# Splitting row maxima with one subtraction, and transposing two token tiles' rows together

## The chip, the cores and the metric

The kernel runs on one core of a Trainium2 chip. The metric is the device time of one execution in microseconds. A core has five engines that run side by side and meet at semaphores: PE (TensorE, matmuls and transposes), DVE (VectorE), ACT (ScalarE), POOL (GpSimd) and SP, which here issues most of the DMA transfers.

## The reference

Two sequences of 512 tokens with 128 features pass three transformer blocks (16 heads of 8 features, a hidden layer of 512) and a fourth block without attention. What the change touches is the softmax of the three attention blocks:

```python
q = rope2d(q, positions)
k = rope2d(k, positions)
attn = jax.nn.softmax(jnp.einsum('bhnd,bhmd->bhnm', q, k) * scale, axis=-1)
o = jnp.einsum('bhnm,bhmd->bhnd', attn, v).transpose(0, 2, 1, 3).reshape(B, N, D)
```

The softmax subtracts each row's maximum before the exponential; the row's sum divides the product with v.

## The kernel before

There are six chains, one for each of three attention blocks and two sequences. Each chain's attention is worked off in two halves of 256 query tokens (`hc`, 12 in all), each half in four groups of four heads (`G`, 48 in all). The order of all work is one long list of letters, `ORDER_TEXT`, written out by hand; every engine's program runs through the same list and takes its own part of each item, so on each engine the items stay in the order of the list.

Scores are computed twice. MAX (letters `m`, `n`) multiplies 128 queries by all 512 keys into one of three `max_ps` banks, and DVE reduces it to one maximum per query (L1151). EXP (letter `E`) computes the transposed scores, keys by queries, into one of four `exp_ps` banks, and ACT takes the exponential (L974). For the maximum to be subtracted in the transposed scores, it has to enter that product: `q_stack` and `k_stack` hold queries and keys, split into three bf16 parts, in stacked rows, and some rows (`MAX_SLOTS`) hold the maximum on the query side and ones on the key side.

The way of a maximum is therefore long. When the eight reductions of a group are done (two token tiles, two halves of the heads, two pairs), SPLIT (letter `S`, on DVE, L1141 and L1142) turns them into two bf16 parts: a first reduction writes the negated maximum rounded to bf16 into the upper half words of `mx`, DVE waits for that result (`settle`), and a second reduction adds it to the maximum and negates, which is the rest. ROWS (letter `R`) then transposes the parts on PE, one transpose for each of two token tiles, 8 rows by 128 columns each (L834), into one `exp_ps` bank; ACT copies 8 rows of 256 columns to `mrows` (L986); SP sends them with one DMA into `q_stack` (L584). The group's first EXP on PE waits for that transfer (semaphore `rows_in_stack`, L671). MAX, EXP, ROWS and the dense products share the banks: PE may fill a bank when DVE (`max_read`) or ACT (`exp_read`) has read what was in it.

SP also issues the copies of the next chain's keys and queries into the stacks (L550), each when POOL has split one of the three parts, and weight loads behind some of the row transfers. POOL computes the rotations, the splits of queries and keys, normalizations and gates with operations on SBUF.

PV (L849) multiplies the exponentials with v. The dense products of the chain before (output projection, hidden layer) and of the chain after (queries, keys) stand between the scores in the list.

Of the kernel before, what the change touches and what calls it, by code (L numbers as in the profile page):

```python
# [52 lines left out]
MAX_BANKS = 3  # L53
EXP_BANKS = 4
RING_P = 16

# [303 lines left out]
def build(nc, ins, y):  # L362
    ctx = ExitStack()
    with ctx:
# [47 lines left out]
        var_eps = sb("var_eps", [P, 4, T])  # L412
        rstd = sb("rstd", [P, 4, T])
        half = sb("half", [P, 5])
        mx = sb("mx", [P, 2, 2, TH, HALVES, 2, 2])
        ones_rows = sb("ones_rows", [4, S], BF16)
        mrows = sb("mrows", [8, 2, HALF], BF16)
        ang, turns = hid_12[:, 0:2], hid_12[:, 2]

        def xhat(slot, t):  # L420
# [112 lines left out]
        def _(sp):  # L533
# [43 lines left out]
            for item in ORDER:  # L577
                name, k, h, c = item
                if name == "ROWS":
                    G = k  # L580
                    hc, g = G // GROUPS, G % GROUPS
                    b = (hc // 2) % NB
                    sp.wait_ge(*read_by_act(item))
                    sp.dma_start(q_stack[MAX_SLOTS, b, 2 * g:2 * g + 2, cols_of(hc % 2)], mrows[:, G % 2, :]).then_inc(rows_in_stack[G % 2], 16)  # L584
                    background(G)
                if name == "ZQ":
                    sp.wait_ge(*read_by_act(("EXP", 2 * (k - NB) + 1, HALF_BEATS - 1, 1)))
                    sp.dma_start(q_stack[MAX_SLOTS, k % NB], k_stack[ZERO_SLOTS, k % NB]).then_inc(stacked_q[k % NB], 16)
                if name == "DK":
                    if k < NB and c == 0:  # L590
                        sp.wait_ge(k_zero[k], 1)
                        sp.wait_ge(ones_tile_set, 1)
                        sp.dma_start(k_stack[MAX_SLOTS, k], ones_rows[:, :].unsqueeze(1).to_broadcast([4, PAIRS, S])).then_inc(ones_set[k], 16)
                    stack(k, 0, c, k_stack, PARTS_K, split_k, SPLIT_K_NO, stacked_k)
                if name == "DQ":
                    if c == 0 and k == 1:
                        sp.wait_ge(q_zero[k], 1)
                    if k > 0:
                        stack(k, 1, c, q_stack, PARTS_Q, split_q, SPLIT_Q_NO, stacked_q)
                if name == "POS":  # L600
                    sp.dma_start(freq[:, :], ins["freq"]).then_inc(pos_in, 16)
                    sp.dma_start(pos_i[:, :, :], ins["pos"]).then_inc(pos_in, 16)
                    sp.wait_ge(q_zero[0], 1)
                    for r in range(len(PARTS_Q)):
                        sp.wait_ge(first_split[1], PARTS_Q[r] + 1)
                        sp.dma_start(q_stack[r::SPREAD, 0, :, HALF:S], parts[:, 1, PARTS_Q[r], HALF:S]).then_inc(stacked_q[0], 16)
                if name == "W2F":
                    b = k % NB
                    sp.wait_ge(*read_by_dve((name, k, h, 0)))
                    sp.dma_start(y[b, cols_of(h)].rearrange("(t p) d -> p t d", p=P), x[:, b, tiles_of(h)[0]:tiles_of(h)[-1] + 1]).then_inc(y_out, 16)  # L610
# [4 lines left out]
        def _(pe):  # L615
# [186 lines left out]
            for item in ORDER:  # L802
                name, k, h, c = item
                if name == "EXP":
                    hc, n, j = k, h, c
                    G = GROUPS * hc + n // GROUP_BEATS
                    if n % GROUP_BEATS == 0 and j == 0:
                        pe.wait_ge(rows_in_stack[G % 2], 16 * (G // 2 + 1))
                    score_for_exp(hc, n, j, 0)
                    score_for_exp(hc, n, j, 1).then_inc(exp_full, 1)  # L810
                elif name == "MAX":
                    hc, m, j = k, h, c
                    q, b = hc // 2, (hc // 2) % NB
                    if m == 0 and hc % 2 == 0:
                        if q < NB:
                            pe.wait_ge(ones_set[b], 16)
                        pe.wait_ge(stacked_k[b], STACK_K * (q // NB + 1))
                        pe.wait_ge(*((stacked_q[b], q_rows_copied(q)) if q > 0 else (first_q, 16 * len(PARTS_Q))))
                    elif m == 0 and q == 0:
                        pe.wait_ge(stacked_q[b], q_rows_copied(q))  # L820
                    score_for_max(hc, m, j).then_inc(max_full, 1)
                    if item in BEFORE_EXP:
                        for filler in range(BESIDE_PRODUCTS):
                            product_beside((j if filler % 2 else 1 - j) if item in ACCOMPANIED else 0)
                elif name == "ROWS":

                    G = k
                    n = EXP_USE[item]
                    pe.wait_ge(max_split, G + 1)
                    take_exp(n)  # L830
                    out = exp_bank(n).bitcast(BF16)
                    for t in range(TH):
                        both_parts = mx[:, G % 2, 1, t].rearrange("p j part a -> p (j part a)").bitcast(BF16)[:, 1::2]
                        mm = pe.transpose(out[0:8, t * P:(t + 1) * P], both_parts, ident_bf[:, :])  # L834
                    mm.then_inc(exp_full, 1)
                elif name == "PV":

                    i = k
                    hc, g, k_tiles = i // QUADS, (i % QUADS) // 2, i % 2
                    q, b = hc // 2, (hc // 2) % NB  # L840
                    pe.wait_ge(*read_by_act(("EXP", hc, 2 * (i % QUADS) + 1, 1)))
                    if i % QUADS == 0:
                        pe.wait_ge(*read_by_act(("V", q, WHOLE, 0)))
                        if i > 0:
                            pe.wait_ge(quad_out, hc)
                    for of_two in range(2):
                        kt = TH * k_tiles + of_two
                        for j in range(4):
                            mm = pe.matmul(pv_ps[32 * j:32 * j + 32, cols_of(g // 2)], v_ones[:, b, kt, 4 * g + j, :], probs[:, (4 * i + j) % RING_P, cols_of(of_two)],  # L849
                                           start=(kt == 0 and g % 2 == 0), stop=(kt == T - 1 and g % 2 == 1))  # L850
                    mm.then_inc(quad_done, 1)
                else:
                    dense(item)
# [3 lines left out]
        def _(act):  # L857
# [106 lines left out]
            for item in ORDER:  # L964
# [16 lines left out]
                elif name == "ROWS":  # L981
                    G, n = k, EXP_USE[item]
                    act.wait_ge(exp_full, n + 1)
                    if G >= 2:
                        act.wait_ge(rows_in_stack[G % 2], 16 * (G // 2))
                    act.activation(mrows[:, G % 2, :], exp_bank(n)[0:8].bitcast(BF16)[:, 0:HALF], ACT.Copy).then_inc(exp_read, 1)  # L986
                else:
                    dense(item)

# [2 lines left out]
        def _(dve):  # L992
# [127 lines left out]
                        dve.wait_ge(max_read, FULL[n])  # L1120

            dve.memset(warm[:, :].bitcast(F32), 0.0).then_inc(first_tile_set, 1)
            dve.memset(mx[:, :, :, :, :, :, :], 0.0)
            dve.memset(half[:, 4:5], 0.0).then_inc(zeros_set, 1)
            dve.memset(half[:, 0:T], -0.5).then_inc(id_ready, 1)
            dve.memset(ones_rows[:, :], 1.0).then_inc(ones_tile_set, 1)
            dve.memset(v_ones[:, 0], 0.0).then_inc(v_set[0], 1)
            dve.wait_ge(v_set[0], 1)
            set_ones(dve, 0)
# [1 line left out]
            for item in ORDER:  # L1131
                name, k, h, c = item
                if name == "SPLIT":

                    G = k
                    upper = mx[:, G % 2, 1].rearrange("p t j part a -> p (t j) (part a)").bitcast(BF16)[:, :, 1::2]
                    for j in range(HALVES):
                        dve.wait_ge(*read_by_dve(("MAX", G // GROUPS, GROUP_BEATS * (G % GROUPS) + GROUP_BEATS - 1, j)))
                    if G >= 2:
                        dve.wait_ge(*read_by_act(("ROWS", G - 2, 0, 0)))  # L1140
                    settle(dve.tensor_reduce(upper[:, :, 2:4], mx[:, G % 2, 0, :, :, 1].rearrange("p t j a -> p (t j) a").unsqueeze(3), AX_X, ALU.max, negate=True))  # L1141
                    dve.tensor_reduce(mx[:, G % 2, 1, :, :, 0].rearrange("p t j a -> p (t j) a"), mx[:, G % 2, :, :, :, 1].rearrange("p both t j a -> p (t j) a both"),  # L1142
                                      AX_X, ALU.add, negate=True).then_inc(max_split, 1)
                elif name == "MAX":
                    hc, m, j = k, h, c
                    G, n = GROUPS * hc + m // GROUP_BEATS, MAX_USE[item]
                    pair, t = max_pair_of(m)
                    if G >= 2 and m % GROUP_BEATS == 0:
                        dve.wait_ge(max_split, G - 1)
                    dve.wait_ge(max_full, FULL[n])  # L1150
                    dve.tensor_reduce(mx[:, G % 2, 0, t, j, 1, pair % 2:pair % 2 + 1], max_bank(n), AX_X, ALU.max).then_inc(max_read, 1)  # L1151
                else:
                    dense(item)

# [265 lines left out]
```

## Time and profile before

| | |
|---|---|
| median of three runs | 373.02 us (370.99, 373.02, 373.16) |
| span of the profiled execution, first to last instruction | 369.9 us |
| PE, DVE, ACT, POOL busy | 97%, 88%, 85%, 51% of the span |
| granted clock of TensorE, mean | 0.995 |

The profile shows one execution. Its own time is known as its span; around it lies what the runs count besides, 3.1 us if it is measured against their median. Busy is the share of the span in which an engine had an instruction under way. PE's instructions are pipelined, so that a matmul which stands behind another counts as busy.

### The profile page before, as it was taken

Reading aid. Unit: us, or ns where it says so; the run is one execution under the profiler, and the core shown is the slowest. Engines: PE = TensorE matmul, PEld = TensorE weight load, DVE = VectorE, ACT = ScalarE, POOL = GpSimd, SP = SyncE. Lnnn points to the kernel's source line nnn. Section 1 sums busy time; section 2 is a strip of 40 time slices with the busy share of each in tenths; the row PEclk is TensorE's granted clock in tenths of the full one; section 3 lists DMA queues with packets and bytes.
Section 4 is the critical chain, followed back from the end, with each engine's and each line's share of the span. In section 5 each row is a group of like instructions: output and inputs, shape, how many; then the busy total and the mean of one; then the engine's idle time right before and its main releaser. Section 6 shows DMA issues by size and latency. Waiting matters only on the chain.

```text
span 369.9 us, 10416 instructions
## 1 busy us (share of the span) xinstructions
PE 359.4 (97%) x3703; PEld 204.8 (55%) x3704; DVE 323.8 (88%) x769; ACT 315.3 (85%) x632; POOL 186.8 (51%) x290
## 2 busy tenths in 40 slices
PE   8999999999999999999999999999999999999996
PEld 3635444446655555655457555565554564557875
DVE  6389999999999799898999999998999999973672
ACT  6304888999999899889999899999899999998874
POOL 5385899953595143771034792216780102023873
PEclk9989999999999999999999999999999999999999
DMA  7810427310015000014000033000041000000001
GB/s 244 224 41 18 119 82 193 102 45 17 6 31 144 3 2 6 2 45 132 4 0 3 3 90 86 4 2 7 1 133 43 2 4 4 2 4 2 1 3 57
DMA packets 17187, 17.64 MB, mean 48 GB/s; under 512 B 2460, under 2 KB 15454, under 8 KB 17120
## 3 DMA queue, kind: packets, MB, share of 16 engines
q1 hardware_dynamic: 15840, 16.19, 15.7%
q10 hardware_dynamic: 1296, 0.79, 0.9%
q8 instruction: 30, 0.49, 0.6%
q14 instruction: 21, 0.17, 0.2%
HBM read 6.62 MB, written 0.52 MB: 19 GB/s over the span
## 4 chain that ended last, share of the span: by engine, by line
PE 43%; POOL 3%; ACT 2%; issue 1%; DVE 1%; POOLq 0%; ACTq 0%
PE pv_ps L849 14%; PE max_ps L662 7%; PE exp_ps L671 7%; PE max_ps L795 4%; PE exp_ps L782 4%; PE exp_ps L717 1%; PE exp_ps L631 1%; POOL rstd L1171 1%; PE max_ps L631 1%; ACT probs L974 1%; PE exp_ps L834 1%; PE max_ps L652 1%; PE max_ps L753 1%; ACT hid L950 1%; PE exp_ps L760 0%
## 5 line engine op out<-in xcount | busy, mean ns | idle before, releaser
L1151 DVE TENSOR_REDUCE mx<-max_ps 128x1 f32<-128x512 f32 x384 | 240.9, 681 | 7.8 <-PE max_ps L662 6.3
L974 ACT ACTIVATE probs<-exp_ps 128x512 f32<-128x512 f32 x384 | 200.2, 604 | 15.9 <-PE exp_ps L671 14.6
L662 PE MATMUL max_ps<-k_stack,q_stack 64*128 64x512 bf16 x384 | 111.3, 384 | 2.6 <-issue 2.0
L849 PE MATMUL pv_ps<-probs,v_ones 128*32 128x256 f32 x1536 | 103.2, 385 | 0.1
L671 PE MATMUL exp_ps<-q_stack,k_stack 64*128 64x256 bf16 x768 | 98.4, 272 | 1.1 <-DMA q_stack<-mrows 1.1
L1170 POOL TENSOR_SCALAR var_eps<-mv 128x2 f32<-128x2 f32 (+2 forms) x33 | 6.4, 193 | 138.2 <-DVE mv L1008 137.2
L849 PEld LDWEIGHTS pv_ps<-probs,v_ones 128*32 128x32 f32 x1536 | 43.0, 109 | 31.9 <-issue 8.8
L671 PEld LDWEIGHTS exp_ps<-q_stack,k_stack 64*128 64x128 bf16 x768 | 41.9, 94 | 29.5 <-ACT probs L974 13.3
L662 PEld LDWEIGHTS max_ps<-k_stack,q_stack 64*128 64x128 bf16 x384 | 31.9, 93 | 46.2 <-DVE mx L1151 27.2
L782 PE MATMUL exp_ps<-hT,w 128*128 128x256 f32 x96 | 26.7, 397 | 0.1
L1171 POOL TENSOR_TENSOR rstd<-var_eps,half 128x2 f32<-128x2 f32 (+2 forms) x33 | 23.5, 713 | 2.7
L986 ACT ACTIVATE mrows<-exp_ps 8x256 bf16<-8x256 bf16 x48 | 17.2, 360 | 7.5 <-PE exp_ps L834 7.4
L950 ACT ACTIVATE hid<-exp_ps,vec 128x256 f32<-128x256 f32 x48 | 20.1, 475 | 1.6 <-PE exp_ps L782 1.2
L795 PE MATMUL max_ps<-wg,hid 128*128 128x128 f32 x160 | 21.1, 283 | 0.0
L795 PEld LDWEIGHTS max_ps<-wg,hid 128*128 128x128 f32 x160 | 19.0, 191 | 1.9 <-issue 1.7
L1244 POOL TENSOR_SCALAR xhat<-x,mv,rstd 128x128 f32<-128x128 f32 x22 | 18.3, 831 | 2.2
L782 PEld LDWEIGHTS exp_ps<-hT,w 128*128 128x128 f32 x96 | 16.1, 189 | 5.7 <-issue 2.0
L1289 POOL TENSOR_TENSOR work<-work,rot 128x256 f32<-128x256 f32 x16 | 11.4, 728 | 12.3 <-ACT work L921 12.1
L1005 DVE BATCH_NORM_STATS2 bst<-x 128x6 f32<-128x128 f32 x64 | 15.5, 282 | 0.6
L908 ACT ACTIVATE hT<-exp_ps,modv 128x256 f32<-128x256 f32 (+1 forms) x22 | 13.0, 595 | 2.1 <-PE exp_ps L717 2.0
L950 ACT ACT_TABLE_LOAD x11 | 14.1, 1283 | 0.7 <-PE exp_ps L782 0.6
L1117 DVE TENSOR_TENSOR x<-max_ps,xg 128x256 f32<-128x256 f32 (+1 forms) x21 | 8.6, 407 | 7.0 <-PE max_ps L795 6.7
(129 smaller groups left out, 480.9 us busy)
## 6 DMA issues: line engine op xcount, KB each, us to landing
k_stack<-parts SPq DMA_DIRECT2D x36, 128.0 KB, 2.7
q_stack<-parts SPq DMA_DIRECT2D x30, 128.0 KB
w<-in_w_dram SPq DMA_DIRECT2D x4, 448.0 KB, 3.7
w<-in_w_dram SPq DMA_DIRECT2D x4, 256.0 KB, 2.9
w<-in_ada_dram SPq DMA_DIRECT2D x1, 896.0 KB, 5.0
w<-in_rows_dram SPq DMA_DIRECT2D x1, 832.0 KB, 6.8
q_stack<-mrows SPq DMA_DIRECT2D x48, 4.0 KB
x<-in_x_dram SPq DMA_DIRECT2D x2, 256.0 KB, 3.4
```

Of the source, the lines that this page charges most:

```text
L662: return pe.matmul(max_bank(n), half(q_stack, b, pair, j)[:, t * P:(t + 1) * P], half(k_stack, b, pair, j), start=True, stop=True)
L671: return pe.matmul(exp_bank(e)[:, of_two * HALF:(of_two + 1) * HALF], half(k_stack, b, pair, j)[:, kt * P:(kt + 1) * P], half(q_stack, b, ...
L782: pe.matmul(exp_bank(n)[:, 0:len(tiles) * P], w1[:, c * P:(c + 1) * P], h_of(name, k, h)[:, cols], start=True, stop=True).then_inc(exp_ful ...
L795: mm = pe.matmul(max_bank(n)[:, tt * D:(tt + 1) * D], hid(k, j)[:, t * P:(t + 1) * P], w2[:, j * D:(j + 1) * D], start=(j == 0), stop=(j = ...
L849: mm = pe.matmul(pv_ps[32 * j:32 * j + 32, cols_of(g // 2)], v_ones[:, b, kt, 4 * g + j, :], probs[:, (4 * i + j) % RING_P, cols_of(of_two ...
L950: act.activation(hid(k, c)[:, cols], exp_bank(n)[:, 0:width], f, bias=bias).then_inc(exp_read, 1)
L974: act.activation(probs[:, tile % RING_P, :], exp_bank(e), ACT.Exp, scale=SCORE_SCALE[hc // 2 // NB]).then_inc(exp_read, 1)
L986: act.activation(mrows[:, G % 2, :], exp_bank(n)[0:8].bitcast(BF16)[:, 0:HALF], ACT.Copy).then_inc(exp_read, 1)
L1005: ins = dve.bn_stats(bst[:, b, t, :], x[:, b, t, :])
L1151: dve.tensor_reduce(mx[:, G % 2, 0, t, j, 1, pair % 2:pair % 2 + 1], max_bank(n), AX_X, ALU.max).then_inc(max_read, 1)
L1171: pool.tensor_tensor(rstd[:, slot, own], var_eps[:, slot, own], half[:, own], ALU.pow).then_inc(rstd_ready, 1)
L1244: pool.tensor_scalar(xhat(slot, t), x[:, b, t, :], mv[:, slot, t, 0:1], rstd[:, slot, t:t + 1], ALU.subtract, ALU.mult).then_inc(xhat_pool, 1)
```

## The change

SPLIT becomes a single subtraction on DVE: the upper half word of the fp32 maximum is itself a bf16 number, and the maximum minus that is the rest. Both parts keep the maximum's sign, so the key side holds minus ones (`minus_rows`) in place of ones. `mx` has three sets instead of two times two, and a group's first MAX reduction waits for the eviction of the group three before. ROWS is one transpose with 16 columns (two tiles, two halves, two parts, two pairs), ACT copies 16 rows of 128 columns, and SP sends two transfers, one for each token tile, each 8 rows of 128 columns. The EXP of the group waits for both.

```diff
-        mx = sb("mx", [P, 2, 2, TH, HALVES, 2, 2])
-        ones_rows = sb("ones_rows", [4, S], BF16)
-        mrows = sb("mrows", [8, 2, HALF], BF16)
+        mx = sb("mx", [P, MAX_SETS, TH, HALVES, 2, 2])
+        minus_rows = sb("minus_rows", [4, S], BF16)
+        mrows = sb("mrows", [16, 2, P], BF16)
...
-                    sp.dma_start(q_stack[MAX_SLOTS, b, 2 * g:2 * g + 2, cols_of(hc % 2)], mrows[:, G % 2, :]).then_inc(rows_in_stack[G % 2], 16)
+                    for t in range(TH):
+                        tile = TH * (hc % 2) + t
+                        sp.dma_start(q_stack[MAX_SLOTS, b, 2 * g:2 * g + 2, tile * P:(tile + 1) * P], mrows[8 * t:8 * t + 8, G % 2, :]).then_inc(rows_in_stack[G % 2], 16)
...
-                        pe.wait_ge(rows_in_stack[G % 2], 16 * (G // 2 + 1))
+                        pe.wait_ge(rows_in_stack[G % 2], 16 * TH * (G // 2 + 1))
...
-                    out = exp_bank(n).bitcast(BF16)
-                    for t in range(TH):
-                        both_parts = mx[:, G % 2, 1, t].rearrange("p j part a -> p (j part a)").bitcast(BF16)[:, 1::2]
-                        mm = pe.transpose(out[0:8, t * P:(t + 1) * P], both_parts, ident_bf[:, :])
-                    mm.then_inc(exp_full, 1)
+                    upper_halves = mx[:, G % MAX_SETS].rearrange("p t j part a -> p (t j part a)").bitcast(BF16)[:, 1::2]
+                    pe.transpose(exp_bank(n).bitcast(BF16)[0:16, 0:P], upper_halves, ident_bf[:, :]).then_inc(exp_full, 1)
...
-                    act.activation(mrows[:, G % 2, :], exp_bank(n)[0:8].bitcast(BF16)[:, 0:HALF], ACT.Copy).then_inc(exp_read, 1)
+                    act.activation(mrows[:, G % 2, :], exp_bank(n)[0:16].bitcast(BF16)[:, 0:P], ACT.Copy).then_inc(exp_read, 1)
...
-                    upper = mx[:, G % 2, 1].rearrange("p t j part a -> p (t j) (part a)").bitcast(BF16)[:, :, 1::2]
-                    for j in range(HALVES):
-                        dve.wait_ge(*read_by_dve(("MAX", G // GROUPS, GROUP_BEATS * (G % GROUPS) + GROUP_BEATS - 1, j)))
-                    if G >= 2:
-                        dve.wait_ge(*read_by_act(("ROWS", G - 2, 0, 0)))
-                    settle(dve.tensor_reduce(upper[:, :, 2:4], mx[:, G % 2, 0, :, :, 1].rearrange("p t j a -> p (t j) a").unsqueeze(3), AX_X, ALU.max, negate=True))
-                    dve.tensor_reduce(mx[:, G % 2, 1, :, :, 0].rearrange("p t j a -> p (t j) a"), mx[:, G % 2, :, :, :, 1].rearrange("p both t j a -> p (t j) a both"),
-                                      AX_X, ALU.add, negate=True).then_inc(max_split, 1)
+                    dve.wait_ge(max_read, max(FULL[MAX_USE["MAX", G // GROUPS, GROUP_BEATS * (G % GROUPS) + GROUP_BEATS - 1, j]] for j in range(HALVES)))
+                    words = mx[:, G % MAX_SETS].rearrange("p t j part a -> p (t j) part a")
+                    halves = words.bitcast(BF16)
+                    dve.tensor_tensor(halves[:, :, 1, 1::2], words[:, :, 0], halves[:, :, 0, 1::2], ALU.subtract).then_inc(max_split, 1)
...
-                    if G >= 2 and m % GROUP_BEATS == 0:
-                        dve.wait_ge(max_split, G - 1)
+                    if G >= MAX_SETS and m % GROUP_BEATS == 0 and n == min(MAX_USE["MAX", hc, m, jj] for jj in range(HALVES)):
+                        dve.wait_ge(*read_by_act(("ROWS", G - MAX_SETS, 0, 0)))
```

## Rows read from the trace of the kernel before

**Rows 1.** Head of the page: span, then busy us (share) and instructions.

```profile
span 369.9 us, 10416 instructions
PE 359.4 (97%) x3703; PEld 204.8 (55%) x3704; DVE 323.8 (88%) x769; ACT 315.3 (85%) x632; POOL 186.8 (51%) x290
```

**Rows 2.** Windows: length, busy PE, PEld, DVE, ACT, POOL, granted clock, DMA, GB/s.

```profile
20.00:75.00 55.00, 53.32 (x546) 24.39 (x542) 53.46 (x117) 38.61 (x80) 46.75 (x54) 0.98 0.34 90
75.00:333.00 258.00, 254.84 (x2812) 142.77 (x2808) 241.21 (x549) 241.38 (x479) 108.28 (x179) 1.00 0.11 30
```

**Rows 3.** Waits of PE: who waited for whom, us, times, longest.

```profile
PEld max_ps L662 <- DVE mx L1151: 27.2, 75, 0.8
PEld exp_ps L671 <- ACT probs L974: 13.3, 32, 0.8
PEld exp_ps L671 <- DMA q_stack<-mrows: 3.0, 6, 1.1
...
PE exp_ps L671 <- DMA q_stack<-mrows: 1.1, 2, 0.7
```

**Rows 4.** Groups by form: out<-in, shapes, count, busy us, mean ns, idle before.

```profile
L986 ACT ACTIVATE mrows<-exp_ps 8x256 bf16<-8x256 bf16 x48 | 17.2, 360 | 7.5 <-PE exp_ps L834 7.4
L950 ACT ACTIVATE hid<-exp_ps,vec 128x256 f32<-128x256 f32 x48 | 20.1, 475 | 1.6 <-PE exp_ps L782 1.2
L950 ACT ACTIVATE rot<-exp_ps,vec 128x128 f32<-128x128 f32 x16 | 4.8, 369 | 0.7 <-PE exp_ps L782 0.7
L834 PE MATMUL exp_ps<-ident_bf,mx 128*8 128x128 bf16 x96 | 13.0, 219 | 0.6 <-DVE mx L1142 0.3
L834 PEld LDWEIGHTS exp_ps<-ident_bf,mx 128*8 128x8 bf16 x96 | 5.7, 84 | 12.2 <-DVE mx L1142 5.3 <-issue 4.0
L1035 DVE TENSOR_TENSOR modv<-modv,vec 128x4 f32<-128x4 f32 x1 | 0.2, 161 | 0.0
```

**Rows 5.** Timeline of DVE around a split: start us, us, operation.

```profile
188.69 0.16 DVE L1141 TENSOR_REDUCE mx<-mx 128x8 bf16<-128x8 f32 x1
188.89 0.17 DVE L1142 TENSOR_REDUCE mx<-mx 128x8 f32<-128x16 f32 x1
188.98 0.35 DVE L1099 RECIPROCAL rden<-max_ps 128x32 f32<-128x32 f32 x1
```

**Rows 6.** Timelines of DVE and POOL around three two-input DVE operations.

```profile
18.31 0.54 DVE L1052 TENSOR_TENSOR modv<-modv,vec 128x24 f32<-128x24 f32 x1
...
18.14 0.67 POOL L1307 TENSOR_TENSOR parts<-work,parts 128x256 bf16<-128x256 f32 x1
...
355.37 0.37 DVE L1080 TENSOR_TENSOR work<-work,mask_words 128x128 f32<-128x128 f32 x1
...
355.14 0.46 POOL L1185 TENSOR_TENSOR xg<-xg,x 128x128 f32<-128x128 f32 x1
...
349.74 0.42 DVE L1080 TENSOR_TENSOR hT<-hT,mask_words 128x256 f32<-128x256 f32 x1
...
349.37 0.86 POOL L1244 TENSOR_SCALAR work<-x,mv,rstd 128x128 f32<-128x128 f32 x1
```

**Rows 7.** Timelines of DVE and POOL around two splits.

```profile
45.47 0.17 DVE L1141 TENSOR_REDUCE mx<-mx 128x8 bf16<-128x8 f32 x1
...
45.28 1.28 POOL L1187 TENSOR_TENSOR xg<-x,gate_b 128x512 f32<-128x512 f32 x1
...
267.69 0.17 DVE L1141 TENSOR_REDUCE mx<-mx 128x8 bf16<-128x8 f32 x1
...
267.55 0.73 POOL L1289 TENSOR_TENSOR work<-work,rot 128x256 f32<-128x256 f32 x1 [0.26 <-ACT work L921]
```

**Rows 8.** Timeline of SP: DMA issues at a chain's turn.

```profile
167.37 0.68 SPq L584 DMA_DIRECT2D q_stack<-mrows  x1
...
168.67 3.85 SPq L550 DMA_DIRECT2D q_stack<-parts  x6
```

**Rows 9.** Timeline of PE's weight loads: a group's first exponential scores.

```profile
75.54 0.16 PEld L671 LDWEIGHTS exp_ps<-q_stack,k_stack 64*128 64x128 bf16 x4 [0.17 <-DMA q_stack<-mrows]
```

More of the change, by code:

```diff
@@ L55 @@
 RING_P = 16
+MAX_SETS = 3
 MOD = 14
@@ L592, in _ @@
                         sp.wait_ge(ones_tile_set, 1)
-                        sp.dma_start(k_stack[MAX_SLOTS, k], ones_rows[:, :].unsqueeze(1).to_broadcast([4, PAIRS, S])).then_inc(ones_set[k], 16)
+                        sp.dma_start(k_stack[MAX_SLOTS, k], minus_rows[:, :].unsqueeze(1).to_broadcast([4, PAIRS, S])).then_inc(ones_set[k], 16)
                     stack(k, 0, c, k_stack, PARTS_K, split_k, SPLIT_K_NO, stacked_k)
@@ L984, in _ @@
                     if G >= 2:
-                        act.wait_ge(rows_in_stack[G % 2], 16 * (G // 2))
-                    act.activation(mrows[:, G % 2, :], exp_bank(n)[0:8].bitcast(BF16)[:, 0:HALF], ACT.Copy).then_inc(exp_read, 1)
+                        act.wait_ge(rows_in_stack[G % 2], 16 * TH * (G // 2))
+                    act.activation(mrows[:, G % 2, :], exp_bank(n)[0:16].bitcast(BF16)[:, 0:P], ACT.Copy).then_inc(exp_read, 1)
                 else:
@@ L1122, in _ @@
             dve.memset(warm[:, :].bitcast(F32), 0.0).then_inc(first_tile_set, 1)
-            dve.memset(mx[:, :, :, :, :, :, :], 0.0)
+            dve.memset(mx[:, :, :, :, :, :], 0.0)
             dve.memset(half[:, 4:5], 0.0).then_inc(zeros_set, 1)
             dve.memset(half[:, 0:T], -0.5).then_inc(id_ready, 1)
-            dve.memset(ones_rows[:, :], 1.0).then_inc(ones_tile_set, 1)
+            dve.memset(minus_rows[:, :], -1.0).then_inc(ones_tile_set, 1)
             dve.memset(v_ones[:, 0], 0.0).then_inc(v_set[0], 1)
@@ L1147, in _ @@
                     pair, t = max_pair_of(m)
-                    if G >= 2 and m % GROUP_BEATS == 0:
-                        dve.wait_ge(max_split, G - 1)
+                    if G >= MAX_SETS and m % GROUP_BEATS == 0 and n == min(MAX_USE["MAX", hc, m, jj] for jj in range(HALVES)):
+                        dve.wait_ge(*read_by_act(("ROWS", G - MAX_SETS, 0, 0)))
                     dve.wait_ge(max_full, FULL[n])
-                    dve.tensor_reduce(mx[:, G % 2, 0, t, j, 1, pair % 2:pair % 2 + 1], max_bank(n), AX_X, ALU.max).then_inc(max_read, 1)
+                    dve.tensor_reduce(mx[:, G % MAX_SETS, t, j, 0, pair % 2:pair % 2 + 1], max_bank(n), AX_X, ALU.max).then_inc(max_read, 1)
                 else:
```

## Prediction

> **What bounds the kernel now.** Read the busy line first [rows 1]: PE 97%, DVE 88%, ACT 85% of 369.9 us. PE's share is no measure of need, since a matmul counts as busy while it stands behind others; the waits show that [rows 3]: PE's weight loads waited 27.2 us for a max bank that DVE had not read and 13.3 us for an exp bank that ACT had not read. So the three engines run through a ring of seven PSUM banks, and whoever empties its banks last sets the pace. The busy times by stretch say who that is [rows 2]. From 20 to 75 us, the first 8 of the 48 groups, DVE is busy 53.46 of 55 us and ACT 38.61: DVE alone sets the pace. From 75 to 333 us, 40 groups, DVE is busy 241.21 and ACT 241.38 of 258: they are level, 6.5% idle each, and what is taken from one alone soon leaves the other last. Behind 333 us nothing of this change runs. A group lasts (55 + 258) / 48 = 6.5 us.
>
> **DVE, removed.** A split was two reductions with a wait for the first one's result. From the start of the first to that of the second are 0.20 us, from the second to what follows 0.09 us [rows 5]. One subtraction stands in their place. Its length is read from a subtraction-sized operation with two SBUF inputs and 4 elements, 161 ns [rows 4]; the reductions take 160 and 170 ns [rows 5], so the 0.09 us stay and the 0.20 us go: 48 x 0.20 = 9.6 us of DVE, 1.6 us in the first stretch and 8.0 us in the second. The DVE waits that go with it (for its own step, for the eviction two groups back) had nothing left to wait for. The new one, at a group's first maximum, asks for the eviction of three groups earlier, two group lengths or some 13 us back, and queued behind it is only that maximum itself: nothing.
>
> **DVE, added.** The subtraction reads two operands from SBUF, and both old reductions read one. What that means beside GpSimd is in [rows 6]. An addition of 24 elements, both inputs in SBUF, started at 18.31 us while GpSimd was in a two-input operation from 18.14 to 18.81, and took 0.54 us, until that operation was over; with 4 elements and no GpSimd beside it, 161 ns [rows 4]. At 355.37 us a product of 128 elements took 0.37 us, again until shortly after GpSimd's two-input operation (355.14 to 355.60) had ended. At 349.74 us a product of 256 elements ran 0.42 us beside a GpSimd operation with one tensor input (349.37 to 350.23), and ended before it: not held. So I price the new operation as held until the end of any two-input GpSimd operation that is under way. Laying the 48 split starts over GpSimd's operations, 14 start inside one; the first is the split at 45.47 us inside 45.28 to 46.56, the last that at 267.69 inside 267.55 to 268.28 [rows 7]. The remainders, 1.09 and 0.59 us for these two, add up to 6.8 us, 2.1 us of it in the first stretch. DVE works in order, so the next maximum waits too. Bounds: nothing (the trace shows the hold in two places, both outside the scores), and 8.9 us if one-input GpSimd operations hold as well, under which 8 more splits start.
> The Trainium skill, SBUF — State Buffer, section SBUF: two separate sides, has VectorE and GpSimd share one port pair under an exclusive lock, which a VectorE operation with two SBUF inputs needs against any GpSimd operation that reads SBUF, for the whole instruction. The two held cases agree with it, the one at 349.74 us does not. By that rule the bill would be the 8.9 us and the forecast 2 us higher.
>
> **ACT.** The eviction goes from 8 rows of 256 to 16 of 128. It took 360 ns [rows 4]; the nearest pair that differs in columns alone is the hidden layer's, 475 ns at 256 and 369 ns at 128, so 0.105 us less, 48 x 0.105 = 5.0 us, of which 4.2 us in the second stretch. Bounds: nothing, if the two-byte source is not paced by columns, and half of 360 ns, 8.6 us.
>
> **PE.** Two transposes of 219 ns kept PE busy 13.0 us / 48 = 0.27 us a group [rows 4]; one leaves 0.22, so 0.05 us, 2.4 us in all. The load of 8 columns takes 84 ns beside the matmul ahead of it; where two loads become one of 16, that is at most one load's time again, so the bounds are 0.05 us lost and 0.08 gained with a load saved.
>
> **The DMA, added.** Each group's rows now travel in two transfers, issued one after the other by SP. Six such issues in a row took 3.85 us, 0.64 us each [rows 8], so the second lands 0.64 us later than the single one did. ACT gives back 0.105 and PE 0.05 us, which leaves 0.48 us, or 0.28 us where the split itself was awaited. PE stands still where it already waits for the rows: 6 + 2 times, 4.1 us [rows 3]. One is at 75.54 us [rows 9]; queued behind it in PE are the scores for both the maxima and the exponentials. 8 x 0.48 = 3.8 us of new PE standstill; with eight more groups that come close, at half of it, 5.7 us; with the split's gain taken off, 8 x 0.28 = 2.2 us. SP has room, except where the next chain's copies queue: the rows at 167.37 us stand ahead of six query copies from 168.67 us on [rows 8], and these move by 0.64 us, once. How much reaches the end depends on how far PE is ahead. While it waits 27.2 us for DVE it is often ahead by a bank or two; I take 1.5 us of the 3.8.
>
> **The sum.** First stretch, DVE alone: -1.6 + 2.1 = +0.5 us. Second stretch: DVE -8.0 + 4.7 = -3.3, ACT -4.2, PE -2.0; all three links shorten by a like amount, -3.0 us. Late rows: +1.5 us. Together -1.0 us, so 369.9 - 1.0 = 368.9 us of span. The span is 3.1 us under the median of the runs, 373.02; with the same 3.1 us around it the forecast is 372.0 us. Without the hold the change would be a clear gain; the hold takes two thirds of what DVE saves.
>
> **The rivals.**
> *DVE is not held.* If the subtraction slips between GpSimd's operations, the first stretch gains 1.6 us and the second 4.2 (ACT then last) to 8.0 (DVE last). With 1.5 us of late rows that is -4.3 to -8.1 us, 364.9 to 368.7. For it: the held cases are few and outside the scores, and DVE has been the engine waited for longest. Against it: two of two cases beside two-input operations were held. 368 us, chance 0.22.
> *The rows come too late, and it tells.* The place is PE's first exponential score of a group, the price 5.7 us plus 0.64 us at the chain's turn. It decides once more than 2.5 us of that standstill reach the end, since the engines give back 0.5 - 3.0 = -2.5 us. If all of it passes, +3.8 us, 376.8. For it: PE feeds both other engines, so its standstill drains both rings at once, and the order leaves eight groups no room today. Against it: at the wait of 75.54 us PE lost 0.17 us only [rows 9], and up to three max banks stand full ahead of DVE. Chance 0.16.
> *ACT's copy does not shrink with columns.* Then the second stretch is ACT's, unchanged, and the others gain beside it: +0.5 - 0.5 + 1.5 = +1.5 us, 374.5. Chance 0.10, inside one per cent.
> *One-input GpSimd operations hold it too.* Eight more splits wait, 8.9 - 6.8 = 2.1 us: 374.1. For it: only one case in the trace speaks against it. Against it: that case, 0.42 us for 256 elements under an operation of 0.86 us [rows 6], shows no delay at all. Chance 0.12, inside one per cent.
>
> **Chances and range.** The forecast has the remaining 0.40. A measurement of this kernel can tell about 1% from no change, 3.7 us: under 369.3 or over 376.7. Faster takes most of the first rival and a little of the forecast, 0.24. Slower takes half of the second, where all of its standstill passes, and a little of the rest, 0.11. Same, 0.65. The range reaches to the first rival's 367 below; above, to 376.5, most of the late rows.
>
> **What would show it.** One DVE subtraction of about 160 ns a group in most groups and 0.3 to 1.2 us in a dozen, each ending just behind a GpSimd two-input operation; evictions near 255 ns; a transpose of 219 ns; 96 row transfers 0.64 us apart in pairs; PE's waits for rows up from 4.1 to 6 to 10 us; DVE's busy time down by about 3 us, not 9. The prediction is wrong in its main step if no subtraction is held (the time falls to 368 or less), and wrong the other way if the waits for rows pass 10 us and DVE and ACT both show new idle time behind them.

## The result and the profile after

The changed kernel takes 376.85 us (median of four runs, 375.50 to 378.16) beside 372.39 us for the kernel before in the same runs: a ratio of 1.0123, 95% interval 1.0080 to 1.0166. The forecast was 372.0 us, 1.0 us less than before; it is 4.9 us too low, outside its range, and had the wrong sign. The profiled execution's span went from 369.9 to 375.0 us.

Where a reading turns on it, medians are also given "at like clock", over the executions with a mean granted clock of TensorE of 0.995 or more: those of the kernel before at 0.991 or less took 1 to 3 us longer, and the traces show the lower of the two levels (1.2 GHz) for 3.4 us or more near 20 us, or not at all.

The head of the page of the changed kernel, span and busy us, answers to [rows 1]:

```profile
span 375.0 us, 10226 instructions
...
PE 358.9 (96%) x3656; PEld 201.0 (54%) x3656; DVE 323.3 (86%) x721; ACT 311.6 (83%) x632; POOL 186.6 (50%) x290
```

No engine is busy longer than before: PE 0.5, DVE 0.5 and ACT 3.7 us less. DVE's busy time includes the time for which the new subtraction is held (5.5 us, below). So the 5.1 us are time in which engines wait. The windows, with columns as in [rows 2], show the two stretches:

```profile
20.00:75.00 55.00, 52.15 (x515) 23.12 (x511) 52.62 (x102) 36.28 (x76) 46.41 (x53) 0.97 0.34 90
75.00:333.00 258.00, 251.53 (x2741) 137.88 (x2742) 238.66 (x505) 235.86 (x474) 105.93 (x176) 1.00 0.11 29
```

All three links have less busy time in the second window than in [rows 2] (DVE 241.21 to 238.66, ACT 241.38 to 235.86, PE 254.84 to 251.53). But a fixed window holds less of the list when the kernel is later, so the same work has to be compared. From DVE's 65th maximum to its last, the kernel before took 261.43 us, with PE, DVE and ACT busy 257.97, 246.57 and 244.85 us; the changed one took 264.15 us, with 257.60, 244.78 and 241.89 us. The links did shorten, by 0.4, 1.8 and 3.0 us where the forecast had 2.0, 3.3 and 4.2, and the stretch got 2.7 us longer. The waits of the changed kernel (who for whom, us, times, longest) answer to [rows 3]:

```profile
PEld max_ps L665 <- DVE mx L1147: 30.9, 87, 0.9
ACT probs L974 <- PE exp_ps L674: 22.3, 39, 3.0
PEld exp_ps L674 <- ACT probs L974: 14.0, 36, 0.8
...
DVE mx L1147 <- PE max_ps L665: 11.6, 24, 1.8
...
PEld exp_ps L674 <- DMA q_stack<-mrows: 7.3, 12, 1.2
...
PE exp_ps L674 <- DMA q_stack<-mrows: 3.0, 7, 0.8
```

Two lines of the kernel before that belong beside these:

```profile
ACT probs L974 <- PE exp_ps L671: 14.6, 30, 2.6
...
DVE mx L1151 <- PE max_ps L662: 6.3, 17, 1.2
```

Waits for rows went from 4.1 to 10.3 us, PE's waits for DVE went up too, and ACT and DVE stand idle longer behind PE. The two rows of waits for rows count some standstills twice: the matmuls' waits (PE) fall at the same moments as waits of the weight loads (PEld), before at 60.46 and 170.14 us. By the weight loads alone the standstill grew from 3.0 us at 6 places to 7.3 us at 12. The sums of both rows serve below only to compare kernels. The changed operations by form answer to [rows 4] and [rows 5]:

```profile
L986 ACT ACTIVATE mrows<-exp_ps 16x128 bf16<-16x128 bf16 x48 | 12.1, 254 | 7.1 <-PE exp_ps L835 7.0
L1139 DVE TENSOR_TENSOR mx<-mx 128x8 bf16<-128x8 f32 x48 | 13.7, 286 | 0.6
L835 PE MATMUL exp_ps<-ident_bf,mx 128*16 128x128 bf16 x48 | 10.5, 221 | 1.5 <-DVE mx L1139 1.2
L835 PEld LDWEIGHTS exp_ps<-ident_bf,mx 128*16 128x16 bf16 x48 | 4.1, 87 | 11.7 <-issue 5.4 <-DVE mx L1139 5.0
```

Each local price is near its forecast: eviction 254 ns for 255, transpose 221 for 219, one weight load for two. The subtraction has a minimum of 161 ns and a median of 177, but a mean of 286. Three of them on DVE's and POOL's timelines (start us, us), to be set beside [rows 6] and [rows 7]:

```profile
45.85 1.17 DVE L1139 TENSOR_TENSOR mx<-mx 128x8 bf16<-128x8 f32 x1
...
44.47 2.51 POOL L1183 TENSOR_TENSOR xg<-x,gate_b 128x512 f32<-128x512 f32 x2
...
63.36 0.43 DVE L1139 TENSOR_TENSOR mx<-mx 128x8 bf16<-128x8 f32 x1
...
63.15 0.62 POOL L1226 TENSOR_SCALAR hid<-hid 128x512 f32<-128x512 f32 x1
...
69.17 0.17 DVE L1139 TENSOR_TENSOR mx<-mx 128x8 bf16<-128x8 f32 x1
...
68.40 1.92 POOL L1223 TENSOR_SCALAR hid<-hid 128x512 f32<-128x512 f32 x1
```

The first ends 0.04 us after POOL's two-input operation (46.98). Thirteen of 48 were longer than a free one, 11 beside a two-input operation and 2 beside one with one tensor input, by 5.5 us together (7.7 us for the 13, 0.172 for each of the rest); the prediction had 14 and 6.8 us. The second was held by an operation with one tensor input; the third, under another such operation, was not.

Where the time came in shows when the start of the same PE instruction in both traces is subtracted. The lag is nearly flat for tens of us and grows at a few places (a choice of the larger steps, worked out from the two traces, us):

| start before | start after | lag, from to | what PE waited for there |
|---|---|---|---|
| 37.16 | 37.98 | 0.29, 0.82 | rows |
| 45.93 | 47.07 | 0.43, 1.14 | split held at 45.85 |
| 55.83 | 57.67 | 1.43, 1.84 | split held at 56.79 |
| 75.54 | 77.68 | 1.59, 2.14 | rows [rows 9] |
| 113.86 | 116.51 | 2.12, 2.66 | rows |
| 174.38 | 176.79 | 2.12, 2.41 | first maximum of a chain |
| 215.81 | 218.17 | 2.11, 2.36 | split held at 217.43 |
| 227.30 | 230.76 | 2.37, 3.46 | first maximum of a chain |
| 233.50 | 237.45 | 3.40, 3.94 | rows |
| 279.82 | 284.62 | 3.93, 4.80 | first maximum of a chain |
| 290.33 | 295.35 | 4.48, 5.02 | rows |
| 331.56 | 336.84 | 4.46, 5.29 | rows |

These steps are 3.5 us for rows, 1.4 for held splits and 2.3 at chains' turns, 7.2 together; the smaller steps, up and down, give some 2 us back. The kind that the prediction passed over stands at the turns. PE's timeline there, before and after (start us, us; in brackets the idle time before it):

```profile
227.30 0.37 PE L662 MATMUL max_ps<-k_stack,q_stack 64*128 64x512 bf16 x1 [0.55 <-issue]
```

```profile
230.76 0.37 PE L665 MATMUL max_ps<-k_stack,q_stack 64*128 64x512 bf16 x1 [1.64 <-issue]
```

"issue" names no releaser, but SP's timelines show it, first of the kernel before, then of the changed one:

```profile
217.26 0.68 SPq L584 DMA_DIRECT2D q_stack<-mrows  x1
...
220.76 4.67 SPq L550 DMA_DIRECT2D q_stack<-parts  x6
```

```profile
219.98 1.40 SPq L587 DMA_DIRECT2D q_stack<-mrows  x2
...
223.99 4.82 SPq L551 DMA_DIRECT2D q_stack<-parts  x6
```

The last of the six query copies was issued at 224.84 before and at 228.21 after, and PE started 2.46 and 2.55 us later: about when it had landed (the page of the changed kernel has a median of 2.6 us to landing for such copies into `k_stack`). At 174 and 280 us it is the same, 2.47 to 2.55 us. Two row transfers a group stand ahead of these copies where one stood.

### The profile page after: what moved, and what is told of

It is laid out like the page before. It is cut to its first block, busy times and chain, and to the rows that moved or that the text cites. A ratio compares the mean times of both kernels' runs of the same rounds, so it can differ in the third digit from the quotient of the medians.

```text
span 375.0 us, 10226 instructions
## 1 busy us (share of the span) xinstructions
PE 358.9 (96%) x3656; PEld 201.0 (54%) x3656; DVE 323.3 (86%) x721; ACT 311.6 (83%) x632; POOL 186.6 (50%) x290
## 4 chain that ended last, share of the span: by engine, by line
PE 72%; DVE 7%; DMA 5%; ACT 5%; issue 4%; POOL 3%; SPq 1%; POOLq 0%; ACTq 0%
PE pv_ps L849 19%; PE max_ps L665 13%; PE exp_ps L674 11%; PE max_ps L798 7%; PE exp_ps L785 7%; DVE mx L1147 4%; DMA q_stack<-mrows 4%; ACT probs L974 4%; PE exp_ps L634 3%; PE exp_ps L720 2%; PE max_ps L634 2%; PE pv_ps L644 2%; PE max_ps L756 2%; PE max_ps L655 1%; PE exp_ps L835 1%
## 5 line engine op out<-in xcount | busy, mean ns | idle before, releaser
L849 PEld LDWEIGHTS pv_ps<-probs,v_ones 128*32 128x32 f32 x1536 | 40.7, 109 | 33.6 <-issue 9.1
L986 ACT ACTIVATE mrows<-exp_ps 16x128 bf16<-16x128 bf16 x48 | 12.1, 254 | 7.1 <-PE exp_ps L835 7.0
```

## The experiments

Ratios are against the kernel before in the same runs, with 95% intervals.

**The second transfer, with and without the rest.** e1 is the changed kernel with one transfer, which leaves out the second tile's maxima; e2 is the kernel before with two.

```diff
-for t in range(TH):
-    sp.dma_start(q_stack[MAX_SLOTS, b, 2 * g:2 * g + 2, tile * P:(tile + 1) * P], mrows[8 * t:8 * t + 8, G % 2, :])
+sp.dma_start(q_stack[MAX_SLOTS, b, 2 * g:2 * g + 2, cols_of(hc % 2)], mrows[0:8, G % 2, :])
```

> The changed kernel with one row transfer per group instead of two, of the old size (8 rows of 256 columns); the second token tile's maxima are left out, zeros travel in their place. Theory 1 (late rows): the change lost its time because the second transfer is issued 0.64 us after the first and PE's new standstill of 6.2 us (waits for rows 4.1 to 10.3 us) reaches the end nearly whole. Then PE's waits for rows fall back to 3 to 4.5 us and the time to 369 to 372 us, under the kernel before. Theory 2 (held subtraction): the loss is DVE standing behind GpSimd, 5.8 us in 13 splits, and the late rows are hidden; then the time stays at 375 to 377 us.

> The kernel before with nothing changed but that each group's rows travel in two transfers, one for each token tile. Theory 1 (late rows): nothing is given back here by ACT, PE or DVE, so PE's waits for rows rise from 4.1 to 10 us or more and the time to 377 to 380 us. Theory 2 (held subtraction): the lateness is hidden, 372 to 374 us.

e1: 373.88 us, 1.0075 (1.0051 to 1.0100), waits for rows 2.0 us. e2: 379.71 us, 1.0214 (1.0186 to 1.0242), waits for rows 14.9 us. The transfer alone costs more than the whole change, and without it the change is still no gain: there are two prices.

**The subtraction alone, then without its hold.** e3 puts only the subtraction into the kernel before; e4 goes back to two one-input reductions in the 12 groups that were held.

```diff
+if G in HELD:
+    settle(dve.tensor_reduce(..., halves[:, :, 0, 1::2].unsqueeze(3), AX_X, ALU.max, negate=True))
+    dve.tensor_reduce(words[:, :, 1], ..., AX_X, ALU.add).then_inc(max_split, 1)
+else:
     dve.tensor_tensor(halves[:, :, 1, 1::2], words[:, :, 0], halves[:, :, 0, 1::2], ALU.subtract).then_inc(max_split, 1)
```

> The kernel before with the subtraction and its three sets of maxima, but with two transposes, an eviction of 8 rows by 256 columns and one transfer. Theory 1 (late rows): DVE gives 9.6 us and loses about 5.8 us to GpSimd, nothing else moves, 369 to 372 us. Theory 2 (held subtraction): 375 us or more, since the holds stay and ACT and PE give nothing back.

> As the subtraction alone, but in the 12 groups whose subtraction was held longest in the changed kernel's trace the split is two reductions with one input each. Theory 1 (late rows): DVE is rid of about 5.5 us of holds and pays 12 x 0.2 = 2.4 us, so up to 3 us are gained on the subtraction alone, 367 to 371 us, most of it before 75 us where DVE sets the pace. Theory 2 (held subtraction): the holds are the loss, so 4 to 6 us under the subtraction alone.

e3: 373.25 us, 1.0057 (1.0036 to 1.0077). e4: 371.97 us, 1.0014 (0.9987 to 1.0040). The subtractions of each (ns, minimum, median, maximum):

```profile
L1140 DVE TENSOR_TENSOR mx<-mx x48: 160/177/1150, 27.5 to 329.3; 128x8 bf16<-128x8 f32 x48
```

```profile
L1145 DVE TENSOR_TENSOR mx<-mx x36: 158/176/420, 27.0 to 326.3; 128x8 bf16<-128x8 f32 x36
```

The hold costs some 0.4% here. What surprised is e4: DVE's busy time is 4.6 us under that of the kernel before (319.2 to 323.8), and the ratio shows no gain. At like clock there is one of 1.0 us (370.58 us in seven executions, 371.55 in fifteen of the kernel before).

**Which engine paces?** e5, e6 and e7 cut one engine's work in the kernel before. They leave out 64 of 512 keys in the maxima, 64 of 512 columns in most exponentials, and 64 of 256 queries in three quarters of the products with v.

```diff
-dve.tensor_reduce(..., max_bank(n), AX_X, ALU.max)
+dve.tensor_reduce(..., max_bank(n)[:, 0:448], AX_X, ALU.max)            # e5
-act.activation(probs[:, tile % RING_P, :], exp_bank(e), ACT.Exp, ...)
+act.activation(probs[:, tile % RING_P, 0:448 ...], exp_bank(e)[:, 0:448 ...], ACT.Exp, ...)   # e6
-mm = pe.matmul(pv_ps[...], v_ones[...], probs[:, ..., cols_of(of_two)], ...)
+mm = pe.matmul(pv_ps[..., o:o + wide], v_ones[...], probs[:, ..., p:p + wide], ...)           # e7
```

> The kernel before with each of the 384 maximum reductions over 448 of the 512 keys (the last 64 keys are left out of the maximum). DVE has 384 x 0.067 = 26 us less to do. Theory P (PE's own list sets the pace from 75 us on, DVE before that): only the first stretch gains, 64 reductions x 0.067 = 4.3 us, 366 to 369 us. Theory R (the three engines share the pace, as the prediction had it): a third or more of the 26 us, 358 to 364 us.

> The kernel before with the exponentials over 448 of the 512 columns of a tile from the 17th tile on (64 columns keep older values). ACT has some 368 x 0.06 = 22 us less to do. Theory P: 370 to 372 us, nothing or nearly nothing. Theory R: 360 to 366 us.

> The kernel before with 192 instead of 256 moving columns in three quarters of the products with v (the last 64 queries get only a part of their sum). PE has 96 x 1.0 us x 3/4 x 1/4 = 18 us less to do. Theory P: 10 us or more of it reach the end, 355 to 362 us. Theory R: a third, 364 to 368 us.

e5: 0.9941 (0.9906 to 0.9975). e6: 0.9988 (0.9960 to 1.0015). e7: 0.9948 (0.9919 to 0.9977). DVE's cut took 20.0 us off its busy time of [rows 1] (323.8 to 303.8) and gave 2.2 us: no engine paces alone. So they were put together:

> The cuts of e5 and e6 together in the kernel before, without PE's: maxima over 448 of 512 keys and exponentials over 448 of 512 columns from tile 17 on (a part of the scores and probabilities is left out). Their sum is -0.7%, with PE's -1.2%, and all three together gave -3.1%. Theory that PE is a third wall of the same height: DVE and ACT alone give little over their sum, 368 to 369.5 us, and the rest of e9's gain needs PE's cut. Rival, DVE and ACT are the two level links and PE only follows: most of e9's gain is there already, 362 to 365 us.

> The three cuts of e5, e6 and e7 together in the kernel before: maxima over 448 of 512 keys, exponentials over 448 of 512 columns from tile 17 on, and 192 of 256 moving columns in three quarters of the PV matmuls (so a part of the scores, of the probabilities and of the PV product is left out). Alone they moved the time by -0.6%, -0.1% and -0.5%, 4.6 us in all. Theory of level chains (DVE, ACT and PE are so close that whichever is shortened leaves another last): the three together are worth far more than their sum, -10 us or more, about 361 us or less. Rival, a chain of handovers of fixed length (semaphores, transfers, the order) that no engine's work sets: about the sum of the parts, -4 to -6 us, 366 us.

e15 (DVE and ACT): 0.9901 (0.9878 to 0.9924). e9 (all three): 360.48 us, 0.9691 (0.9647 to 0.9735). One by one the cuts give 1.2% in sum; together 3.1%, and two thirds of that come only where PE's is added. The window from 75 to 333 us of e15 and of e9:

```profile
75.00:333.00 258.00, 253.55 (x2843) 143.44 (x2839) 225.17 (x553) 230.54 (x481) 109.48 (x183) 1.00 0.11 29
```

```profile
75.00:333.00 258.00, 251.19 (x2891) 149.86 (x2887) 226.27 (x567) 233.86 (x495) 112.72 (x188) 1.00 0.11 29
```

With DVE and ACT idle 27 to 33 us, e15's PE instructions in that stretch rise by 31 only (2812 in [rows 2]), e9's by 79. PE is a wall as high as the other two. The prediction took its 97% for standing behind others.

**A delay on one engine.** e10 adds a small write on DVE behind each maximum.

```diff
 dve.tensor_reduce(..., max_bank(n), AX_X, ALU.max).then_inc(max_read, 1)
+dve.memset(spare[:, 32 * hc + 2 * m + j:32 * hc + 2 * m + j + 1], 0.0)
```

> The kernel before with one more small operation on DVE (a memset of one column of a spare tile, an estimate of 0.06 us each) behind each of the 384 MAX reductions: some 23 us more of DVE, about as much as e5 took away, which gave 0.6%. Theory of level chains: a delay is not the mirror of a saving, and a third or more of it reaches the end, +8 us or more, 379 us or over. Rival, slack that is the same both ways: about 8% of it passes as in e5, +2 us, 373 us.

375.12 us, 1.0083 (1.0050 to 1.0117): between the two figures. The dose was mis-sized, as its rows show (groups: busy us, mean ns):

```profile
L1152 DVE TENSOR_REDUCE mx<-max_ps 128x1 f32<-128x512 f32 x384 | 243.8, 685 | 5.7 <-PE max_ps L663 4.0
L1153 DVE MEMSET spare<- 128x1 f32 x384 | 22.7, 59 | 0.0
```

The writes lie beside the end of the reductions, and DVE's busy time rose by 3.6 us (323.8 to 327.4), not 23. Against 3.6 us the 3.1 us of the time are most of it, where e5 passed on one part in nine of a saving. The profiled execution alone would not show that (span 370.8 us), so this rests on the medians.

**The savings without the two prices.** e11 is the changed kernel with e4's mixed split, e12 the changed kernel in the same runs, e13 is e11 with e1's single transfer.

> The changed kernel with its two transfers, where in the 12 groups whose subtraction was held beside GpSimd the split is two one-input reductions. Theory that the hold is a part of the change's price: 1.3 to 1.8 us under the changed kernel in the same runs (e3 to e4 gave 1.3), about 374.8 us. Rival, the rows come late and that alone tells: no difference from the changed kernel, within 0.5 us, or up to 1 us slower, since a pair of reductions takes 0.2 us longer in groups not held.

> The changed kernel as it is, beside the others on the same chip, to tell e11 from it. Both theories: 376 to 377 us, 1.2% over the kernel before; with e1 at +0.75% the second transfer would be worth some 0.5% of it.

> The changed kernel with one transfer of 8 rows of 256 (as e1, the second token tile's maxima are left out) and with two one-input reductions in the 12 held groups (as e11): one transpose, the short eviction and most subtractions stay, the hold and the second transfer go, so that DVE, ACT and PE all save, about 4, 5 and 2 us. If the second step of the sum was right and the savings are passed on where all three engines shorten (as in e9, where the three cuts together gave over twice their sum), 2 to 3 us under the kernel before, about 369 us. Rival, savings of this small size are lost in the waits of the list whichever engines have them: no better than the kernel before and e4, 371.5 to 372.5 us. The row waits go back to 2 to 4 us by both.

e11: 376.03 us, 1.0110 (1.0063 to 1.0158). e12: 376.68 us, 1.0148 (1.0096 to 1.0200). e13: 370.39 us, 0.9990 (0.9969 to 1.0011). e11 and e12 alone don't separate; their difference of 0.4% is that of e3 and e4. e13 keeps the savings on all three engines and drops the second transfer and most of the hold (3 subtractions are still held in its trace, by 1.2 us, since their places have moved). It gains 0.1%, within its uncertainty; at like clock it is 1.0 us (369.85 us in eight executions, 370.87 in sixteen of the kernel before).

From e13 to e11 only the second transfer returns, +1.2%, some 4.5 us. Beside the hold the same transfer costs less, 0.5 to 0.7%: e1 is at 1.0075, the changed kernel at 1.0123 and 1.0148. The hold in its turn costs 0.85% with one transfer (e13 to e1, 1.2 to 4.5 us of hold in the traces) and 0.1 to 0.4% with two (e11 to the changed kernel). So the two prices overlap and can't be added. Lines of e13, the busy line and its longest kind of wait on PE:

```profile
PE 357.5 (97%) x3655; PEld 201.5 (55%) x3656; DVE 319.7 (87%) x734; ACT 310.2 (84%) x632; POOL 186.3 (50%) x290
```

```profile
PEld max_ps L664 <- DVE mx L1151: 32.1, 89, 0.8
```

DVE has 4.1, ACT 5.1 and PE 1.9 us less to do than in [rows 1], and PE waits for DVE more than in [rows 3], 32.1 for 27.2 us: a part of the savings became waits. Its lag against the kernel before says more. It falls from 1.12 us at 28 us, behind a subtraction that is still held, to -1.61 us ahead of the last group's rows, so 2.7 us are gained over most of the list. There 0.87 us are lost again, because these rows landed 2.70 us after their issue, for 1.69 before. The DMA packets of the traces show why: in e13 a fetch of 8 KB of instructions ran from 329.38 to 329.96 us, and the last packets of the rows went from 329.96 us on; in the kernel before the rows' packets were over at 331.16 us and the fetch came at 331.71.

**Moving the transposes up.** e8 (on e4) and e14 (on the changed kernel) move the letter `R` of seven groups up in the list by 1 to 9 items (group 30 by one, which the expectation of e14 leaves out).

> The mixed split, with the transposes of seven groups whose split had long been done moved up by one to nine items in the list. Theory 1 (late rows stall PE, whose list sets the pace): the waits for rows fall from about 4 us to 2, and the time to 369.5 to 371 us, under the kernel before. If the waits fall and the time does not, 371.5 to 373 us, another wait stands behind them.

> The changed kernel with the transposes of six late groups (6, 13, 19, 31, 35, 40) moved up by 1 to 9 items in the list, as far as their splits allow. If the late rows make the time by themselves, the row waits fall from 10 to about 6 us and the time by 1 to 2 us against the 376.7 of the changed kernel. Rival, the split's own end and the eviction behind ACT's queue set when rows leave, so the list position buys nothing (as in e8): row waits stay near 10 us, time within 0.7 us of the changed kernel or above it.

e8: 1.0031 (1.0003 to 1.0058), waits for rows 5.4 us. e14: 376.16 us, 1.0153 (1.0117 to 1.0189), with these waits:

```profile
PEld exp_ps L674 <- DMA q_stack<-mrows: 4.6, 8, 1.2
...
PE exp_ps L674 <- DMA q_stack<-mrows: 1.5, 3, 0.8
```

Both expectations missed, the second by half: e8's waits for rows did not fall (4.1 us in e4), and e14's fell from 10.3 to 6.1 us, but the time did not move. So the sum of these waits is no price list.

**The second transfer taken apart.** e16 and e17 issue a spare transfer, for which no engine waits, behind and ahead of the kernel before's one row transfer.

```diff
 sp.dma_start(q_stack[MAX_SLOTS, ...], mrows[:, G % 2, :]).then_inc(rows_in_stack[G % 2], 16)
+sp.dma_start(spare[:, G, :], ident[0:8, 0:64]).then_inc(spare_in, 16)      # e16; e17 has it one line up
```

> The kernel before, where SP issues one more transfer of the same kind (8 rows of 256 bytes, a constant into a spare tile that nobody waits for) right behind each group's rows. It brings e2's second issue and second transfer without its delay of the rows. If the landing, 0.64 us later, is the price of the second transfer: no change, 371 to 372.5 us, row waits near 4 us. Rival, the price lies in the issue itself (SP's queue, the load on the DMA engines): a large part of e2's 2.1%, 376 us or more.

> The same spare transfer, issued ahead of each group's rows, so that the rows are one transfer as in the kernel before but land some 0.64 us later. If the late landing is the price: as e2, +1.5 to +2.2%, 377 to 379.5 us, row waits of 10 to 15 us. Rival, the price is in waiting for two transfers or in the issue: under +1%, and the same as with the spare transfer behind.

e16: 374.72 us, 1.0097 (1.0064 to 1.0131). e17: 380.57 us, 1.0232 (1.0194 to 1.0271), as e2. Waits for rows in e16, then in e17:

```profile
PEld exp_ps L677 <- DMA q_stack<-mrows: 2.8, 5, 1.5
...
PE exp_ps L677 <- DMA q_stack<-mrows: 1.1, 1, 1.1
```

```profile
PEld exp_ps L677 <- DMA q_stack<-mrows: 11.1, 16, 1.7
...
PE exp_ps L677 <- DMA q_stack<-mrows: 4.8, 11, 1.2
```

Each theory is half right: without any later row the extra transfer alone costs 1.0%, the later landing 1.3% more. In e16 the lag against the kernel before grows at few places, most at two turns, at 174.38 us from 0.44 to 1.52 and at 227.30 us from 1.51 to 3.12 us. PE and SP of e16 there:

```profile
230.42 0.37 PE L668 MATMUL max_ps<-k_stack,q_stack 64*128 64x512 bf16 x1 [2.15 <-issue]
...
220.23 0.71 SPq L589 DMA_DIRECT2D spare<-ident  x1
...
224.69 3.85 SPq L552 DMA_DIRECT2D q_stack<-parts  x6
```

The copies start at 224.69 for 220.76 us, and PE stands 2.15 us for 0.55: it is SP's queue that passes the extra issues on.

**Relieving SP at the turns.** e18 gives two of the six query copies of the last three chains to POOL's queue, in the kernel before.

```diff
+if k > 2 and h == 1:
+    for r in BY_POOL:
+        pool.wait_ge(split_q, 3 * SPLIT_Q_NO[k, h] + PARTS_Q[r] + 1)
+        pool.dma_start(q_stack[r::SPREAD, b], parts[:, 1, PARTS_Q[r], :]).then_inc(by_pool[k, r], 16)
```

> The kernel before, where two of the six query copies of the last three chains are issued by POOL's queue, which has just made their parts and has nothing to do behind them, instead of SP's. In the kernel before the first maximum score of these chains, at 174.38, 227.30 and 279.82 us, starts 2.5 us after SP's last query copy was issued, which is how long such a copy takes to land. Theory that SP's queue is the link that sets the time at these three turns: the last copy goes 1.3 us earlier, the turn with it, and 1 to 3 us of the whole, 368 to 370 us. Rivals: the banks are next in line at once, no more than 0.5 us gained, 370.5 to 371.5 us; or POOL's own transfers take longer than the two issues saved, 371.5 to 374 us.

370.80 us, 1.0003 (0.9980 to 1.0027): no gain beyond the uncertainty, and 0.7 us at like clock (370.45 us in nine executions, 371.12 in sixteen). The copies did go earlier (in the profiled execution PE's standstill at the turn of 227 us fell from 0.55 to 0.06 us), and the kernel came 0.38 and 0.49 us earlier at two of the three turns. So SP's queue is a bound there, but earlier copies earn less than later ones cost. No complete version tried beats the kernel before by more than its uncertainty.

## Why the prediction was wrong

*The step that failed* is "all three links shorten by a like amount, -3.0 us", and with it the -2.5 us that "the engines give back". e1 has this part of the change, with one transfer, and took 0.75% more, 2.8 us. Three things in the step were wrong.

First, it set the hold off against DVE's savings as if a microsecond of either were worth the same. The hold has a price of its own: from e13 to e1 it is 0.85%, some 3.2 us, for 3.3 us more of hold in the traces. Second, the savings pass on far less than that: in e13 DVE, ACT and PE have 4.1, 5.1 and 1.9 us less to do, and the gain is 0.4 us, at most 1.2 by its interval, and 1.0 at like clock. Third, by the prediction's own rule the last link sets the pace, so the stretch could shorten by the least saving, PE's 2.0 us, and not by 3.0; of PE's 2.0 us the changed kernel shows 0.4. The prediction had taken PE's 97% for matmuls that stand behind others; e9 against e15 shows a wall.

Three walls of one height would pass on the least saving, as e9's large cuts largely did (11.1 us, where PE's busy time, the least cut, fell by 15.9). The 2.7 us that e13's trace gains over most of the list fit that too, and one late landing took a third of them back. So it is shown that little of a small saving reached the end (e4, e6, e13, e18), not that small savings are lost as such; which wait takes each other piece stays open.

*The term that was mis-sized* is "Late rows: +1.5 us". The second transfer costs 1.8 to 2.7 us beside the hold (e1 to the changed kernel) and some 4.5 us without it (e13 to e11). The "6 + 2 times" of the prediction count two of the six standstills twice. By its counting the standstill for rows had been put at 3.8 us more and came as 6.2; by the weight loads alone it grew by 4.2 us, at 12 places for 6. And a good part of the price is not lateness at all (e16): the prediction saw that the query copies "move by 0.64 us, once", and the lag grew by 0.3 and 1.1 us at the turns of 174 and 227 us, where PE waits for them. The turn at 280 us grew as well, but e1, with one transfer, shows that too (from 0.64 to 2.03), so it isn't the transfer's. How the 4.5 us divide between landing and queue in the changed kernel stays open, since e14's fewer waits bought nothing.

*First stretch, +0.5 us.* The hold had the forecast size up to 75 us (2.3 us for 2.1), but from the first maximum to the 65th the changed kernel took 47.59 us for 45.39: held splits and late rows each show in PE's start there.

*Right as priced:* 13 held subtractions for 14, 5.5 us for 6.8; eviction, transpose, loads; the second issue 0.64 us behind the first (rows land 2.35 us after the first issue, 1.71 before, medians). The splits took 2.5 us less of DVE, about the 2.8 of the forecast, but DVE's busy time in all fell by 0.5 us and not by about 3, as other operations took more.

*The rivals.* "The rows come too late, and it tells" had 376.8 us, close to what was measured, at the right place, PE's exponential scores; but it reached the figure by passing on all of the standstill against gains of 2.5 us, and neither is what the runs show, so the close figure is luck. The prediction's own sign for this side came: the waits for rows passed 10 us, with new idle time of DVE and ACT behind PE. "DVE is not held" and "ACT's copy does not shrink" fell with the first rows. One-input operations do hold at least once (63.36 us). The Trainium skill, SBUF — State Buffer, section SBUF: two separate sides, would have every GpSimd operation that reads SBUF hold such a subtraction: the one at 63.36 us agrees, the one at 69.17 us, 0.17 us long inside an operation that ran 1.15 us on, does not.

## What to carry to other kernels

In a kernel whose order is written out and whose PE, DVE and ACT are all over 80% busy, price a change by what it makes later at up to its full size (the hold alone: 3.2 us for 3.3), and count what it makes earlier at a small part (a ninth in e5) until every other link at that place is shown to have room. Two delays can overlap, so measure them apart and together. Subtract the starts of the same instructions in two traces: a lag that is flat between steps names the places, where sums of waits mislead. A queue that is idle on the average (SP) must be read where it is full, at the stage's turn.

## What was not expected of the hardware

A DVE write of 59 ns behind a reduction of 685 ns lies mostly within it: 384 of them, 22.7 us, added 3.6 us of busy time, though the kernel took 0.8% longer. A transfer of 2 KB that no engine waits for costs SP's queue 0.64 to 0.72 us, as much as the row transfer of 4 KB, and 48 of them cost the kernel 1.0%. POOL's queue issued two copies of 128 KB in 1.12 to 1.31 us, about SP's rate (four in 2.55 us). A fetch of 8 KB of instructions held up the last packets of a row transfer, which landed in 2.70 us for 1.69 (e13).
